# A fused attention and mixture-of-experts kernel: the query copy moves from ScalarE to VectorE, and the head gets extra products

## What was changed

From the third batch on (`new > 1`), the copy of the queries from `p6` to `q_sb` is taken out of ScalarE's list, where it stood between the scores' groups 0 and 1, and put into VectorE's list, behind the residual and ahead of the statistics of the second layernorm. Batch 1 is still copied by ScalarE in the first period. At the head, `stay_busy` gets a width, and 1, 3 and 3 products of 256 columns are added in three places. The program's results are the same.

```diff
@@ ScalarE, each period
                 if choice is not None and p < NB - 1:
                     exponent(choice)
-                if new is not None:
-                    copy_q(new)
                 square(core, 1)
@@ VectorE
+            def copy_q(b):
+                dve.wait_ge(q_done, b + 1)
+                after(dve, scored, GROUPS * (b - 1))
+                nc.vector.tensor_copy(q_sb[b % 2][:, :], p6[:, :]).then_inc(q_ready, 1)
@@ VectorE, each period
                     residual(tail)
                     if p == NB:
                         first_left(first)
+                if new is not None and new > 1:
+                    copy_q(new)
+                if tail is not None:
                     norm2_stats(tail)
@@ TensorE
-            def stay_busy(n, bank):
+            def stay_busy(n, bank, wide=4):
 
                 for _ in range(n):
-                    mm(bank, ones[:, :], ones[:, :].unsqueeze(1).broadcast_to([P, 4, P]))
+                    mm(bank[:, 0:wide * P], ones[:, :], ones[:, :].unsqueeze(1).broadcast_to([P, wide, P]))
 
             stay_busy(2, sc[:, 0, :])
+            stay_busy(1, sc[:, 0, :], 2)
             transpose_xn(0)
+
+            stay_busy(3, sc[:, 0, :], 2)
 
             pe.wait_ge(wk_in, 16)
             pe.wait_ge(xnT_ready, 1)
             project_half(first_k[0], wk_sb, 0, half_k)
             pe.wait_ge(wq_in, 16)
             project_half(first_q[0], wq_sb, 0, half_q)
+            stay_busy(3, sc[:, 0, :], 2)
```

## The computation

```python
x = x + attention(layernorm(x), Wq, Wk, Wv, Wo)     # 16 heads of 16 features, values of 8
x = x + experts(layernorm(x), gate_w, gate_b, w1, b1, w2, b2)
# attention, causal:  A = (q k^T * scale) ** 2 * lower_triangle
#                     o = (A @ v) / (A.sum(-1) + eps)
# experts: the gate's softmax picks two of 8 experts for each token; of the two,
# the one with the higher number writes the output:
#                     h = relu(x * weight @ w1[e] + b1[e]);  y = h @ w2[e] + b2[e]
```

## Baseline

| | before |
|---|---|
| time, median of 3 runs | 254.47 us (254.21 to 254.52) |
| the profiled execution, its own time | 255.17 us |
| its span | 253.3 us |
| TensorE (PE) busy | 240.1 us, 95% |
| VectorE (DVE) busy | 184.5 us, 73% |
| ScalarE (ACT) busy | 190.7 us, 75% |
| GpSimd (POOL) busy | 164.9 us, 65% |
| chain that ended last | PE 82%, DVE 7%, issue 3%, DMA 3% |
| query copy on ScalarE, whole batch | 15 times, 586 ns |

### Profiler output for the unedited kernel

The page is one execution under the profiler, slowest core; times in us unless marked ns, Lnnn a source line. Parts: engine busy times, 40 slices in busy tenths (PEclk is TensorE's granted clock), DMA queues, the critical chain, the costliest instruction groups (busy, mean ns, idle before and its releaser), DMA issues.

```text
span 253.3 us, 9030 instructions
## 1 busy us (share of the span) xinstructions
PE 240.1 (95%) x3059; PEld 195.2 (77%) x3059; DVE 184.5 (73%) x670; ACT 190.7 (75%) x420; POOL 164.9 (65%) x190
## 2 busy tenths in 40 slices
PE   7898999999899999999999999897999999999993
PEld 2666777777677777767777777656999999999992
DVE  4772465887797799899789789857887466665561
ACT  2597898897878988988989887547778786676650
POOL 6374473764786797787785687870266367777775
PEclk9999999999999999999999999999999999999998
DMA  3578999999995000000000000167867489776310
GB/s 90 152 208 295 326 355 351 351 347 345 346 331 187 7 24 23 1 25 13 13 21 14 13 24 25 42 205 190 229 175 181 118 273 275 226 220 203 127 49 10
DMA packets 31693, 40.58 MB, mean 160 GB/s; under 512 B 3442, under 2 KB 24468, under 8 KB 31648
## 3 DMA queue, kind: packets, MB, share of 16 engines
q1 hardware_dynamic: 29376, 35.76, 46.7%
q0 software_dynamic: 2272, 4.25, 4.9%
HBM read 17.98 MB, written 22.48 MB: 160 GB/s over the span
## 4 chain that ended last, share of the span: by engine, by line
PE 82%; DVE 7%; issue 3%; DMA 3%; ACT 2%; SPq 2%; POOL 1%; DVEq 0%; POOLq 0%; ACTq 0%
PE sc L1169 33%; PE p L1169 23%; PE av L1169 22%; PE p L1172 4%; DMA xr<-expert_rows 2%; ACT scores L429 1%; DMA rows<-in_L_attn_hidden_states 1%; SPq L318 1%; SPq L377 1%; POOL out L643 1%; DVE best L843 1%; DVE k_sb L742 1%; DVE o_sb L780 1%; ACT scores L431 1%; DVE score L863 0%
## 5 line engine op out<-in xcount | busy, mean ns | idle before, releaser
L599 POOL TENSOR_SCALAR_AFFINE_SELECT scores<-scores 128x1024 f32<-128x1024 f32 x64 | 70.8, 1107 | 42.2 <-ACT scores L431 42.1
L429 ACT ACTIVATE scores<-sc 128x1152 f32<-128x1152 f32 x64 | 72.4, 1131 | 25.3 <-PE p L1169 16.6
L1169 PE MATMUL sc<-q_sb,k_sb 32*128 32x128 f32 (+1 forms) x904 | 59.6, 347 | 2.6 <-issue 0.9
L1169 PEld LDWEIGHTS sc<-q_sb,k_sb 32*128 32x128 f32 x904 | 45.9, 184 | 17.4 <-issue 10.1
L643 POOL DMA_INDIRECT out<-y_sb,xr x39 | 38.5, 987 | 18.4 <-issue 8.5
L1169 PE MATMUL av<-scores,v_ext 128*32 128x256 f32 (+1 forms) x1024 | 48.4, 329 | 0.0
L1169 PE MATMUL sc<-xwT,w_t 128*128 128x128 f32 x312 | 45.7, 276 | 0.6 <-ACT xwT L535 0.4
L1169 PEld LDWEIGHTS sc<-xwT,w_t 128*128 128x128 f32 x312 | 40.9, 192 | 1.1 <-issue 1.1
L1169 PEld LDWEIGHTS av<-scores,v_ext 128*32 128x32 f32 x1024 | 28.6, 109 | 15.7 <-issue 1.3
L627 POOL DMA_INDIRECT expert_rows<-rows,slot_i x32 | 32.3, 1010 | 11.0 <-issue 7.5
L547 ACT ACTIVATE hT<-sc,b_sb 128x128 f32<-128x128 f32 x95 | 28.9, 366 | 11.3 <-PE sc L1169 11.1
(11 more groups left out here) (160 smaller groups left out, 395.5 us busy)
## 6 DMA issues: line engine op xcount, KB each, us to landing
expert_rows<-pad_rows SPq DMA_DIRECT2D x11, 1572.0 KB, 18.4
w_t<-in_L_ffn_w SPq DMA_DIRECT2D x39, 256.0 KB
xr<-expert_rows SPq DMA_DIRECT2D x39, 65.5 KB, 2.7
rows<-in_L_attn_hidden_states SPq DMA_DIRECT2D x16, 128.0 KB, 2.6
out<-y_sb,xr POOLq DMA_INDIRECT x39
b_sb<-in_L_ffn_b SPq DMA_DIRECT2D x1, 512.0 KB, 5.3
expert_rows<-rows,slot_i POOLq DMA_INDIRECT x32, 2.5
wk_sb<-in_L_attn_Wk SPq DMA_DIRECT2D x1, 128.0 KB, 2.4
```

The costliest lines, as they stand in the source:

```text
L429: nc.scalar.activation(scores[g][:, 0:3, :, :].rearrange("p c a t -> p c (a t)"), sc[:, 0:3, 0:SW], ACT.Square, scale=Q_SCALE).then_inc(sq ...
L599: nc.gpsimd.affine_select(out=scores[g][:, :, 0:2, :], in_=scores[g][:, :, 0:2, :], compare_op=ALU.is_ge, fill=0.0, base=0, pattern=[[0, G ...
L1169: return nc.tensor.matmul(o, lhsT=l, rhs=r, start=start, stop=stop)
```

## Measured

The kernel now needs 0.97% more time.

The changed kernel takes 257.24 us (median of 38 runs; 38 of the kernel before beside them gave 255.27 us). The ratio of its runs to those of the kernel before is 1.0097, 95% interval 1.0077 to 1.0116: about 2.5 us slower, more than twice what was forecast. The runs of the kernel before lie in two groups, 24 of 38 at 253.8 to 256.5 us and 13 at 257.5 to 260.6 us (one more took 795.45 us); a likely cause, at the kernel's head, turned up in the experiments. In 11 of the 40 executions of the changed kernel whose granted clock is on record the mean granted clock was 0.989 to 0.993, and these took 258.2 us or more; the other 29, at 0.995 to 1.0, took 256.35 to 258.3 us, so the loss is there without a lowered clock too.

What follows compares the result with a forecast made beforehand. TensorE was taken to bound the attention, at about 9.75 us a period, 9.96 us with routing. Losses of together 1.0 to 1.5 us gave 254.5 + 1.1, about 255.5 us, range 254.0 to 257.0.

Steps and rivals of the forecast that it cites:

- The copy is off ScalarE's path: Attention, ScalarE: the copy ends at 92.67 us, then 0.28 us idle; nothing comes back for the 14 moved copies.
- The copy costs VectorE about 0.7 us: VectorE: the 128x512 copy from PSUM, sized by its key product of the same shape, 0.71 us.
- In periods without routing it idles over a microsecond, and the copy fits: VectorE, periods without routing: over a microsecond of idle time has room for the added copy.
- In routing periods ... the keys 0.5 us later and TensorE held about 0.35 us in each of three: Routing periods from 89 us: 0.2 us of room, keys 0.5 us later, TensorE held about 0.35 us in three.
- to slide under the next mask: VectorE, routing periods: operations ahead of `picked` slide under the same GpSimd mask, later the division under the next.
- The bank held in the last batch's period, 0.4 us: Last batch's period: the residual comes late, and the copy behind it holds group 2's bank some 0.4 us.
- The head's products move the first scores by no more than 0.1 us: Kernel's head: added products fill waits of 0.55 and 0.52 us; first scores move at most 0.1 us either way.
- The way to the other side: Masks swallow VectorE's extra time, head's products bring TensorE to full speed sooner: 253.9 us; chance of faster 0.18.
- an absorber of delay: VectorE, routing periods: some of the 0.7 us is absorbed, as `picked` (1.12 us) already waits for GpSimd's mask.

## Review

### Why the prediction was wrong

It forecast the right direction and too small a loss (1.1 us, 255.5 us; measured 257.24 us, outside the range to 257.0), and it put the loss in the wrong periods. Its own terms, three times 0.35 us and once 0.4 us, add up to 1.45 us and not to 1.1; with them it would have said 255.95 us, still 1.3 us short.

A period is the pipeline's work on one batch, about 10 us; the odd ones from the fifth on hold the routing choice, the even ones don't. The masks are GpSimd's affine selects of the scores, 1.10 us each.

- **The copy is off ScalarE's path.** Right. ScalarE's busy time fell from 190.7 to 183.4 us, its idle time before the squares rose from 25.3 to 35.0 us, and TensorE's groups started no sooner for it.
- **The copy costs VectorE about 0.7 us.** Right: 0.68 us each.
- **"In periods without routing it idles over a microsecond, and the copy fits."** This is the step that failed. VectorE has 1.05 us idle there, but a 0.68 us copy doesn't simply use up 0.68 of it: it pushes the next small operations onto GpSimd's masks, and those on SBUF operands that land there last until the mask ends. In period 8 `nm` (the scaled means) slipped under the next mask and used up the idle time, and the division of the attention took 1.34 us instead of 0.42 us, so that the keys came late for TensorE and `shifted` (the gate's logits less their maximum) took 1.66 us instead of 0.19 us, ahead of 1.26 us of ranking work that before had run ahead of the mask. The whole next period then started 1.5 us late on VectorE. With the head's products in both, and the copy on VectorE in the even periods alone, those that I had called free, the kernel took 255.75 us against 253.92 us with no copy moved, and its attention lost 1.48 us.
- **"In routing periods ... the keys 0.5 us later and TensorE held about 0.35 us in each of three."** Wrong taken by itself: with the copy in the odd periods alone, which hold the routing choice, the kernel took 254.46 us (with the head's products), and periods 9, 11 and 13 lost nothing, since one of the two operations that record the choice, `onehot` and `picked`, is held by a mask in any case (`picked` 1.12 us before, `onehot` 0.87 us there). The division, which was to slide under the next mask, was under it already: 1.23 us at 96.98 us in the kernel before. The waits are there in the change (0.20, 0.43, 0.20 and 0.44 us for the keys, 0.51 us twice for the score bank) because the period before had already made VectorE late; they lie in periods 8 to 11, two of the four waits for the keys at the ends of 8 and 10, and period 13 has none.
- **The bank held in the last batch's period, 0.4 us.** Right: 0.35 us in the change and with the copy on VectorE in the odd periods alone.
- **The head's products move the first scores by no more than 0.1 us.** Right for the change (0.02 us). In other traces with the same products they came 0.21 us later or 0.16 to 0.18 us sooner, and in one without them 0.18 us sooner, so the executions differ by more than the products can be shown to do. It was wrong as an account of the head's worth: with these products alone the kernel took 253.92 us, ratio 0.9911 (0.9864 to 0.9957), so they gave back part of what the copy cost. The way to the other side named that time, 253.9 us, for the whole change; that the head alone gives it is chance, for it needed the masks to swallow the copy, and they did the opposite.

The main cause of the measured outcome: 0.68 us more on VectorE's list in each of 14 periods, made larger by GpSimd's masks in periods 8 to 11, where 2.79 of the 3.14 us are lost. With the copy alone, and the head as before, the attention lost 3.14 us between period 8 and its end, the same as in the full change. With the copies left on ScalarE and an idle copy of that size put on VectorE it lost 2.43 us, so the length of VectorE's list explains most of it. That the masks are what holds these operations is read from the traces, where they end with a mask; no run moved or shortened a mask. The remaining 0.7 us go with the copy's holding the score bank, but weren't isolated: with the copy ahead of the residual the bank came free in time and as much was lost on other waits. The head's products took back some of it: none of the ten runs with them alone took over 254.74 us, where 13 of 38 of the kernel before took 257.5 us or more. The 0.94 us that the trace of the change gains at 67 us can't be put down to them, since a kernel without them gains it too.

The Trainium skill, page "SBUF — State Buffer", section "Who interferes with whom", says that VectorE and GpSimd share one pair of SBUF ports under an exclusive lock, that a VectorE operation with two SBUF inputs contends with a GpSimd one that reads SBUF, and that one with a single SBUF input outside its two-port modes doesn't. The traces agree: the residual (one operand in PSUM) took its 0.42 us and the copy out of PSUM its 0.68 us wholly beside masks (at 81.44 us before and 123.84 us in the change), while two-operand operations in SBUF were held. `den`, the divisor, has one operand in SBUF and was held too, 1.02 us against 0.19 us; no trace shows in which mode it ran. I had a held operation in hand (`picked`, 1.12 us) and read it as an absorber of delay. It is one only for an operation that is held in any case; for one that would have run free it adds a mask's length or more (`shifted`, 1.66 us instead of 0.19 us).

### What to carry to other kernels

Idle time of an engine is not free room if its operations can be held by another engine's: before giving it more work, follow the list behind the new operation, and for each next one ask whether it now starts beside the other engine's long operation and what waits behind it. Try a change that acts in alternating periods in each kind of period alone; here the kind that looked full absorbed the work, and the kind that looked idle lost 1.5 us. When two edits come together, time each: here the head's products gained and the copies lost.

### What the runs showed of the hardware that was not expected

- **The head ran at about half speed in one of the eight traced executions, and probably in others.** In the profiled execution of the kernel with the copies moved and the head as before, the first key and query products took 1.19 and 1.06 us instead of 0.67 and 0.59 us, and period 2 began 2.92 us late, though the granted clock in the profile's columns reads 1.00 all through these first 20 us. Runs 3 us longer fit that: 13 of 38 of the kernel before lie at 257.5 us or more against a lower group around 254.5 us. Of the 38 further runs of it made beside the experiments 15 took over 257 us, and 11 of these 15 show a mean granted clock of 1.0, so a throttle that the profile records isn't what lengthens them. With the products that fill the pauses of 0.55 and 0.52 us and the copies left on ScalarE, none of ten runs was above 254.74 us. That it is TensorE's clock at the lower of its levels, 1.2 instead of 2.4 GHz, is likely by the durations, but the column doesn't show it. The Trainium skill, page "TensorE: Matmul & The Clock Gate", Part 1, says that the array runs at half rate until it has been busy, and that how many of a kernel's first products are slow differs from run to run; that the runs fall in two groups agrees.
- **A pause of TensorE at 67 us for which the profile shows no releaser.** In the kernel before, TensorE stands 0.90 us ahead of a transpose, released by nothing that the profile shows:

```profile
68.06 0.41 PE L1172 MATMUL p<-ident,xn 128*128 128x128 f32 x2 [0.90 <-issue]
```

  It was 0.62 us with the copies moved and the head as before, and with the idle copy on VectorE, and absent in the other five traces, with and without the head's products. There is one profile of each kernel, so whether it belongs to a kernel or to an execution stays open, and so does its cause.
- **An operation can be held from before the mask's recorded start.** `shifted` began at 89.54 us, the mask at 90.04 us, and both ended at about 91.2 us; `best` and its mask before the change show the same. Other operations of the same kind ran free until then. GpSimd was issuing a scatter just before the mask (89.06 to 90.02 us), and which of the two held VectorE at first isn't told by these traces.
